# Layer-two sweep of a graph network: rows selected a group ahead, squares on ScalarE, compares between links

**Trace summary.** The page is one execution under the profiler, slowest core; times in us unless marked ns, Lnnn a source line. Parts: engine busy times, 40 slices in busy tenths (PEclk is TensorE's granted clock), DMA queues, the critical chain, the costliest instruction groups (busy, mean ns, idle before and its releaser), DMA issues.

```text
span 3201.2 us, 78965 instructions
## 1 busy us (share of the span) xinstructions
PE 2690.4 (84%) x26124; PEld 2292.3 (72%) x26125; DVE 2422.8 (76%) x5321; ACT 1684.5 (53%) x3594; POOL 1641.9 (51%) x1586
## 2 busy tenths in 40 slices
PE   1659999996999999966688988998995788888885
PEld 0549999994888888863388888888984555555552
DVE  7767666655777777745588888888884899999995
ACT  0007777751555555503466666666662666666660
POOL 0007777762666666600255555555550466666661
PEclk9979999998999999988978888778786899999998
DMA  3003222112222111106811111111112222222220
GB/s 146 0 9 83 54 35 38 35 26 56 45 46 48 38 33 33 29 11 283 324 30 30 30 30 30 29 30 30 29 22 82 67 80 82 85 85 85 83 71 3
DMA packets 126766, 191.04 MB, mean 60 GB/s; under 512 B 44644, under 2 KB 103484, under 8 KB 122984
## 3 DMA queue, kind: packets, MB, share of 16 engines
q1 hardware_dynamic: 85032, 175.91, 17.8%
q0 software_dynamic: 41664, 14.30, 4.8%
HBM read 140.63 MB, written 49.47 MB: 59 GB/s over the span
## 4 chain that ended last, share of the span: by engine, by line
PE 39%; DVE 29%; issue 12%; POOL 8%; DMA 8%; DVEq 2%; ACT 2%; SPq 0%; POOLq 0%; ACTq 0%
PE acc L1624 20%; PE acc L1604 14%; POOL rows L676 8%; DVE rows L1528 4%; DVE big L1518 4%; DMA rows<-x_table,gather_row 4%; DVE edge_keys L1497 3%; DMA t_table<-big 3%; DVE big L1536 2%; DVE h_row L1055 1%; ACT msg L798 1%; DVE select L1193 1%; PE acc L1795 1%; PE acc L1771 1%; DVE rows L1070 1%
## 5 line engine op out<-in xcount | busy, mean ns | idle before, releaser
L1624 PE MATMUL acc<-big 128*128 128x144 bf16 (+1 forms) x10044 | 982.4, 267 | 52.6 <-DVE big L1015 36.4
L1624 PEld LDWEIGHTS acc<-big 128*128 128x128 bf16 x10044 | 879.9, 111 | 134.8 <-DVE big L1015 37.6
L738 ACT ACTIVATE node_work<-count,edge_keys 128x128 bf16<-128x128 f32 x2418 | 725.6, 387 | 35.4 <-PE acc L1604 15.5
L1604 PE MATMUL acc<-select,hot_lane 128*128 128x32 f32 (+2 forms) x4836 | 627.2, 291 | 109.8 <-DVE select L1193 109.5
L1604 PEld LDWEIGHTS acc<-select,hot_lane 128*128 128x128 f32 x4836 | 612.2, 208 | 127.5 <-issue 126.0
L676 POOL DMA_INDIRECT rows<-t_table,gather_row x496 | 469.1, 946 | 377.3 <-DVE select L1193 224.2
L676 POOL DMA_INDIRECT rows<-h_table,src_node x434 | 411.5, 948 | 243.6 <-issue 114.9
L676 POOL DMA_INDIRECT rows<-x_table,gather_row x372 | 360.5, 969 | 308.5 <-DMA x_table<-xc 194.8
L744 ACT ACTIVATE hot_lane<-node_work 128x1664 f32<-128x1664 bf16 x186 | 296.0, 1592 | 421.6 <-PE acc L1604 419.4
L1604 PE MATMUL acc<-big,edge_keys 128*128 128x400 bf16 x2418 | 430.8, 333 | 73.8 <-POOL edge_keys L712 73.8
L1035 DVE TENSOR_TENSOR big<-acc,hot_window 128x432 f32<-128x432 f32 (+2 forms) x496 | 294.1, 604 | 226.2 <-PE acc L1624 214.0
(11 more groups left out here) (329 smaller groups left out, 3265.1 us busy)
## 6 DMA issues: line engine op xcount, KB each, us to landing
t_table<-big SPq DMA_DIRECT2D x25, 1840.0 KB, 6.5
hot_lane<-near_rows SPq DMA_DIRECT2D x62, 416.0 KB, 4.3
hot_lane<-window_rows SPq DMA_DIRECT2D x62, 416.0 KB, 3.8
big<-lane_rows SPq DMA_DIRECT2D x62, 224.0 KB, 3.3
big<-lane_rows SPq DMA_DIRECT2D x62, 192.0 KB, 3.3
big<-lane_rows SPq DMA_DIRECT2D x62, 160.0 KB, 3.2
big<-rel_rows SPq DMA_DIRECT2D x62, 160.0 KB, 3.3
rows<-t_table,gather_row POOLq DMA_INDIRECT x496, 2.4
```

The lines of the kernel that those rows point to most:

```text
L738: last = nc.scalar.activation(lane_far[:, k * P:(k + 1) * P], count[:, 0:P], ACT.Abs, scale=-1.0, bias=dst_key[:, bass.ds(g * G + k, 1)])
L1604: return M.matmul(to, lanes, mv, start=False, stop=False, skip_group_check=True)
L1624: last = M.matmul(to[:, k - k0, :], hot_T[ph][s][c][:, k * P:(k + 1) * P], x_part[ph][i][:, c * XW[ph]:(c + 1) * XW[ph]], start=(c == 0 an ...
```

**Timings so far.**

| what | value |
|---|---|
| median of three runs | 3214.81 us (3210.95 to 3215.55) |
| the profiled execution | 3203.0 us, span 3201.2 us |
| PE, DVE, ACT, POOL busy over the whole span | 84%, 76%, 53%, 51% |
| 1800 to 1900 us (inside the sweep): PE, DVE, ACT, POOL busy | 90.34, 83.60, 63.78, 57.60 us |
| granted clock of TensorE in that stretch | 0.82 |

**Reference program.**

```python
h_tan = log_map_zero(h_hyper, c)
msg_tan = jnp.einsum('ei,eio->eo', h_tan[src], rel_weight[etype])
msg_tan = msg_tan + rel_emb[etype]
msg = exp_map_zero(msg_tan, c)      # tanh(sqrt(c) n) * v / (sqrt(c) n), n = norm of v
...
lam = 2.0 / (1.0 - c * jnp.sum(msg * msg, axis=-1) + EPS)
wl = w * lam
numer = jax.ops.segment_sum(wl[:, None] * msg, dst, num_segments=N)
denom = jax.ops.segment_sum(wl, dst, num_segments=N) + EPS
```

**Modification.** On TensorE, layer two's order becomes: relation rows of g+1, source rows of g+2, scatter of g. ScalarE squares the messages. On VectorE, own rows of g+1 are split around the sum of squares, and the compares for g+2 go one by one between the links of the norm chain; two links of it become fused instructions. The wide fallback path is changed alike and does not run here.

```diff
             def hyperbolic(g, s, i):
 
+                act.wait_ge(s_roww, NSW * (g + 1))
+                act.wait_ge(s_landed["l2"][s], 16 * (G - ON_CHIP["l2"]) * (i + 1))
+                nc.scalar.activation(sq_e[:, :, :], rows[:, s, :, 0:D], ACT.Square).then_inc(s_sq, 1)
                 act.wait_ge(s_norm, g + 1)
...
-            NORM_STEPS = 11
+            STEPS = 8
+
+            def step(g, n, ins, filler=None):
 
                 ins.then_inc(s_step["l2"], 1)
-                dve.wait_ge(s_step["l2"], NORM_STEPS * g + n)
+                if filler is not None and has_next(g, 2):
+                    filler()
+                dve.wait_ge(s_step["l2"], STEPS * g + n)
 
+            def square_sums(g):
+
+                dve.wait_ge(s_sq, g + 1)
+                step(g, 1, V.reduce_sum(col["ss"][:, :], sq_e[:, :, :], AX_X))
+                V.tensor_scalar(col["ssc"][:, :], col["ss"][:, :], MIN_NORM, None, ALU.max).then_inc(s_norm, 1)
+
+            def scaled(s, g, i):
 
                 v = rows[:, s, :, 0:D]
+                if has_next(g, 2):
+                    lanes_free("l2", g + 2, s, i + 1)
                 dve.wait_ge(s_tanh, 2 * g + 2)
+                step(g, 2, V.reciprocal(col["rz"][:, :], col["z"][:, :]), lambda: src_chunk("l2", s, 0))
+                step(g, 3, V.tensor_tensor(col["u"][:, :], col["t"][:, :], col["rz"][:, :], ALU.mult), lambda: src_chunk("l2", s, 1))
+                step(g, 4, V.scalar_tensor_tensor(col["a"][:, :], col["u"][:, :], -C, col["u"][:, :], ALU.mult, ALU.mult),
+                     lambda: src_chunk("l2", s, 2))
+                step(g, 5, V.tensor_tensor(col["a"][:, :], col["a"][:, :], col["ss"][:, :], ALU.mult), lambda: rel_chunk(s, 0))
+                step(g, 6, V.tensor_scalar(col["q"][:, :], col["a"][:, :], 1.0 + EPS, None, ALU.add),
+                     lambda: rel_chunk(s, 1).then_inc(s_hotT["l2"], 1))
+                step(g, 7, V.reciprocal(col["q"][:, :], col["q"][:, :]), lambda: own_column("l2", g + 2, s))
+                V.tensor_scalar(msg[:, s, :, D], col["q"][:, :], 2.0, None, ALU.mult)
+                step(g, 8, V.scalar_tensor_tensor(col["f"][:, :], col["q"][:, :], 2.0, col["u"][:, :], ALU.mult, ALU.mult))
+                V.tensor_tensor(msg[:, s, :, 0:D], v, bc(col["f"], D), ALU.mult).then_inc(s_msg, 1)
...
                     if ph == "l2":
-                        squares(s, g)
+                        if has_next(g):
+                            keep(ph, g + 1, 1 - s, 0)
+                        square_sums(g)
+                        if has_next(g):
+                            keep(ph, g + 1, 1 - s, 1)
+                            own_row(ph, g + 1, 1 - s, 0)
+                            own_row(ph, g + 1, 1 - s, 1)
                         if near_path and not_first(g):
                             add_group(ph, g - 1, 1 - s, off)
-                        prepare(g, s, i)
-                        scaled(s, g)
+                        scaled(s, g, i)
...
-                    if has_next(g):
-                        on_chip(ph, g + 1, 1 - s)
+                    ahead(g, s)
...
+                def ahead(g, s):
+
+                    if ph != "l2":
+                        if has_next(g):
+                            on_chip(ph, g + 1, 1 - s)
+                        return
+                    if has_next(g):
+                        relation_rows(g + 1, 1 - s)
+                    if has_next(g, 2):
+                        on_chip(ph, g + 2, s)
```

More of the change, by code:

```diff
@@ L385, in build @@
         s_roww = sem("message_on_chip_ready")
+        s_msg = sem("scaled_message_ready")
+        s_sq = sem("message_squares_ready")
         s_evac = {ph: sem(f"group_sums_added_{ph}") for ph in ("l1a", "l1b", "l2")}
@@ L976, in hot_of @@
                                        keys[:, :, None].to_broadcast([P, G, n]), ALU.is_equal)
-            NORM_STEPS = 11
-            def norm_step(g, n, ins):
+            STEPS = 8
+            def step(g, n, ins, filler=None):
                 ins.then_inc(s_step["l2"], 1)
-                dve.wait_ge(s_step["l2"], NORM_STEPS * g + n)
-            def squares(s, g):
-                v = rows[:, s, :, 0:D]
-                norm_step(g, 1, V.tensor_tensor(sq_e[:, :, :], v, v, ALU.mult))
-                norm_step(g, 2, V.reduce_sum(col["ss"][:, :], sq_e[:, :, :], AX_X))
-                V.tensor_scalar(col["ssc"][:, :], col["ss"][:, :], MIN_NORM, None, ALU.max).then_inc(s_norm, 1)
@@ L992, in scaled @@
-            def scaled(s, g):
-                v = rows[:, s, :, 0:D]
-                dve.wait_ge(s_tanh, 2 * g + 2)
[L996 to L1004, removed]
@@ L1006, in lanes_hot @@
-            def lanes_hot(ph, g, s, i):
-                n = ON_CHIP[ph]
+                if filler is not None and has_next(g, 2):
[6 more added lines that the diff above has]
+            def scaled(s, g, i):
+                v = rows[:, s, :, 0:D]
+                if has_next(g, 2):
+                    lanes_free("l2", g + 2, s, i + 1)
+                dve.wait_ge(s_tanh, 2 * g + 2)
+                step(g, 2, V.reciprocal(col["rz"][:, :], col["z"][:, :]), lambda: src_chunk("l2", s, 0))
[9 more added lines that the diff above has]
+                V.tensor_tensor(msg[:, s, :, 0:D], v, bc(col["f"], D), ALU.mult).then_inc(s_msg, 1)
@@ L1009, in lanes_hot, with src_chunk, rel_chunk, lanes_free @@
+            def src_chunk(ph, s, c):
+                return V.tensor_scalar(hot_T[ph][s][c], lane_row[ph][s], part_c[:, c:c + 1], None, ALU.is_equal)
+            def rel_chunk(s, c):
+                return V.tensor_scalar(hot_R[s][c], rel_row[s], part_r[:, c:c + 1], None, ALU.is_equal)
+            def lanes_free(ph, g, s, i):
                 dve.wait_ge(s_lrow[ph][s], 16 * (i + 1))
@@ L1011, in lanes_hot, with own_column @@
                     dve.wait_ge(s_allw[ph], NS[ph] * (g - 1))
[L1012 to L1015, removed]
                 if ph == "l2":
                     dve.wait_ge(s_rrow[s], 16 * (i + 1))
-                    for c in range(RC):
-                        last = V.tensor_scalar(hot_R[s][c], rel_row[s], part_r[:, c:c + 1], None, ALU.is_equal)
-                last.then_inc(s_hotT[ph], 1)
+                    if later(g):
+                        dve.wait_ge(s_allr, NSW * (g - 1))
+            def own_column(ph, g, s):
+                n = ON_CHIP[ph]
                 if later(g):
@@ L1025, in lanes_hot @@
                                 ).then_inc(s_hotw[ph], 1)
+            def lanes_hot(ph, g, s, i):
+                lanes_free(ph, g, s, i)
+                for c in range(CHUNKS):
+                    last = src_chunk(ph, s, c)
+                if ph == "l2":
+                    for c in range(RC):
+                        last = rel_chunk(s, c)
+                last.then_inc(s_hotT[ph], 1)
+                own_column(ph, g, s)
             def keep(ph, g, s, j):
@@ L1176, in group @@
                         own_messages(g, s)
-                    dve.wait_ge(s_landed[ph][s], 16 * (G - on) * (i + 1))
                     if ph == "l2":
-                        squares(s, g)
+                        if has_next(g):
[5 more added lines that the diff above has]
+                            own_row(ph, g + 1, 1 - s, 1)
                         if near_path and not_first(g):
                             add_group(ph, g - 1, 1 - s, off)
-                        prepare(g, s, i)
-                        scaled(s, g)
+                        scaled(s, g, i)
                         val = msg[:, s, :, :]
                     else:
+                        dve.wait_ge(s_landed[ph][s], 16 * (G - on) * (i + 1))
                         dve.wait_ge(s_row[ph], NS[ph] * (g + 1))
@@ L1191, in group @@
                         hot_of(blocks, 2, dst_blk[:, at(g)]).then_inc(s_blk[ph], 1)
+                        if ph == "l2":
+                            dve.wait_ge(s_msg, g + 1)
                         dve.wait_ge(s_blk[ph], g + 1)
@@ L1627, in on_chip @@
                     last.then_inc(s_allw[ph], 1)
-                if ph == "l2":
-                    relation_rows(g, s)
             def relation_rows(g, s):
@@ L1712, in all_blocks_group @@
                     add(acc_flat[1], zeros_b[:, 0:P], zeros_b[:, 0:WIN_B * FS]).then_inc(s_used[ph], 1)
+                def ahead(g, s):
[7 more added lines that the diff above has]
+                        on_chip(ph, g + 2, s)
                 def sweep(group):
                     on_chip(ph, 0, 0)
+                    if ph == "l2":
+                        relation_rows(0, 0)
+                        on_chip(ph, 1, 1)
                     pairs(pe, group, tail=2)
```

**Effect.** Faster: a run takes 3.7% less time than it did.

The changed kernel takes 3095.35 us (median of four runs, 3094.74 to 3096.53) against 3215.18 us before; the ratio is 0.9628, 95% interval 0.9611 to 0.9645.

The account below looks back on a forecast made before the run. VectorE's program was taken as the sweep's floor. Per group, 1.65 us removed less 0.15 and 0.7 us of new waits gave 0.8, up to 1.5, taken as 1.0; over 62 groups about 63 us, so 3150 us, range 3100 to 3190.

Parts of the forecast that it names:

- The early selection removes 1.04 us a group: Layer-two sweep: VectorE's own-row products wait 1.04 us a group for TensorE's selection; running it a group ahead removes that.
- VectorE's program is the floor: Layer-two sweep: a stretch between messages without the selection wait still took 12.55 us, so VectorE's program bounds a group.
- The compares fill about 0.25 us of gaps between seven links: VectorE's norm chain: compares placed between links fill gaps, saving about 0.25 us a group for seven links.
- New waits of 0.15 and 0.7 us: VectorE waiting for ScalarE, a group: 0.15 us for squares, about 0.7 us for square root and tanh with table loads.
- Net: Layer-two sweep: 1.65 - 0.15 - 0.7 = 0.8 us a group, up to 1.5 without the table wait; taken as 1.0.
- The way to the slower side: TensorE's selection before the scatter delays sums at the lower clock; VectorE waits about 2 us a group, about 3240 us; slower 0.05.
- My reason for the clock, less idle time: TensorE in the sweep: less idle, it should keep the higher clock level more often and stay just under VectorE.

**Why the prediction had the direction right and the size too small.**

The kernel went from 3215.18 to 3095.35 us, 120 us less, where 63 us were forecast. The main cause is TensorE's early selection: with TensorE's new order alone the kernel took 3140.13 us against 3217.58 us, 77 us less, and VectorE's wait for the selection, 1.04 us a group, was gone. The remainder is VectorE's own program, which sets the time of a group (the pace) once that wait is away. A link below is one of the small dependent VectorE instructions that turn a group's norms into its scale factors.

- *The early selection removes 1.04 us a group.* Right: the pace fell by 1.09 us (13.33 to 12.24) with that order alone. But 1.04 us was a mean of two cases, which the forecast did not tell apart. In the kernel before, of the 38 groups between 1700 and 2200 us, the 9 whose 45 selection matmuls took about 3.0 us had no wait, and the 27 in which they took over 4.3 us waited 1.4 us on average (the other two: 4.1 us and 0.13 us). Two neighbouring groups show it, the selection (L1624) and VectorE's products with it (L1035):

```profile
1880.04 4.82 PE L1624 MATMUL acc<-big 128*128 128x144 bf16 x45
...
1883.60 0.61 DVE L1035 TENSOR_TENSOR big<-acc,hot_window 128x432 f32<-128x432 f32 x1 [0.97 <-PE acc L1624]
...
1884.90 0.46 DVE L1035 TENSOR_TENSOR big<-acc,hot_window 128x288 f32<-128x288 f32 x1 [0.69 <-PE acc L1624]
...
1892.41 2.98 PE L1624 MATMUL acc<-big 128*128 128x144 bf16 x45
...
1896.95 0.96 DVE L1035 TENSOR_TENSOR big<-acc,hot_window 128x432 f32<-128x432 f32 x2
```

The granted clock was 0.60 over the first of these selections, a stretch with parts at 1.2 and at 2.4 GHz, and 1.00 (2.4 GHz) over the second. So what the early selection took off VectorE's path is a selection slowed by the lower clock.
- *VectorE's program is the floor.* Right. With TensorE's new order alone VectorE waits for TensorE nowhere. What the rest of the change is worth hangs on that: with the changed VectorE and ScalarE programs under TensorE's old order the kernel took 3283.39 us, 66 us more than before, and VectorE waited 4.0 us a group, because the new order of VectorE asks for the selected rows earlier. The two halves of the change are thus no sum; the VectorE half is worth about 45 us behind the early selection (3140 to 3095) and costs 66 us without it.
- *The compares fill about 0.25 us of gaps between seven links, and nothing else on VectorE gets shorter.* This is the step that failed. VectorE's busy time a group fell from 10.97 us (new TensorE order alone) to 9.68 us, of which the squares are 0.375 us. So links, compares and the new order of VectorE gave 0.92 us of busy time, and gaps and small waits another 0.44 us: 1.36 us in place of 0.25 us. Two parts make it up. The forecast put the shorter chain (a wait left out, two behind other work) and the new place of the own-row products at nothing: with squares and compares both put back they still gave 0.59 us a group, the kernel took 3103.31 us, 37 us less than with TensorE's order alone. And of the compares between links it counted the gaps alone, about 0.25 us; with the compares put back in one block the gaps came to 0.21 us, but VectorE's busy time rose by 0.56 us a group, so the move is worth 0.77 us. A link with a wait behind it takes 0.21 us from start to start; in the changed kernel the next compare starts 0.08 us after a link's start, so about half of the link's 0.17 us is overlapped too.
- *New waits of 0.15 and 0.7 us.* The larger is right: 0.67 us for the tanh, and I foresaw its cause, the table load behind the square. The smaller was to be VectorE's wait for ScalarE's squares; the sum of squares has 0.0 us of idle time in front of it. Another wait of 0.30 us arose, ahead of the first own-row product, which now follows VectorE's own last message sum. That the sum of the new waits came near the forecast, 0.97 against 0.85 us, is in that part luck. What I did not draw from the table load is that the squares' move then does not pay: with the squares back on VectorE alone the kernel took 3085.99 us, 9 us less than the changed one.
- *Net.* Forecast 1.65 - 0.85 = 0.8 us, taken as 1.0; measured 1.09 + 1.29 + 0.44 - 0.97 = 1.85 us a group, against a pace that fell by 1.84 us. Over 62 groups that is 114 us; the traced execution of the kernel before was 12 us faster than its median, so the paces show less than the 120 us of the times.
- *The way to the slower side: the selection two groups ahead, now in front of the scatter, delays the sums, and VectorE waits about 2 us a group.* It did not: the addition of the last group's sums has 0.0 us of idle time in front of it. TensorE's granted clock in the sweep rose from 0.80 to 0.96 (1700 to 2200 us), and with a scatter of 3.04 us the sums were there in time. My reason for the clock, less idle time, is not what the rows show: TensorE was busy 447.45 of 500 us before and 432.27 after. Its waits came to lie elsewhere: before, up to 3.0 us ahead of the scatter, after, up to 2.2 us ahead of the selection. Since VectorE waits for TensorE in neither the changed kernel nor the one with the new order alone (clock 0.88), the clock did not set those times.

On links, the Trainium skill's page VectorE: DVE Perf Modes, section "The DRAIN you can't avoid", says that leaving out the semaphores between chained instructions gains nothing; it also says that "a next op that is not held starts earlier". The trace does not bear out the first, and is in line with the second: 0.21 us from start to start with a wait between, 0.08 us without, and with one wait gone and another moved behind an independent instruction, the same number of instructions, from the first link to the operand of the scatter, took 2.27 us in place of 2.62. The measurement decides here.

**What to carry to other kernels.**

Find first what the busiest engine waits for, and in which groups: a mean wait can be a long one at the lower clock and none at the higher. Here the new program of VectorE paid only with that wait gone and cost 66 us with it in place, since it also took away the work that had covered the wait; a shorter program with that work left in place was not tried. A chain of small dependent instructions costs each link's whole length plus the gap, so independent work between links gains the overlap as well, if that work was not already covering another engine's answer. Before moving a step to ScalarE, see in the timeline whether a table load now falls behind it.

**What the runs showed of the hardware.**

- A small VectorE instruction of 0.17 us lets an independent one start after 0.08 us; followed by a wait for its result, the next starts after 0.21 us.
- VectorE's wait for its own last result cost 0.30 us a group ahead of the own-row product, and 0.08 us ahead of the squares that stood in the same place (3.6 us in 44). The first has more semaphores to wait for; whether that is the reason was not tried.
- A table load took 1283 ns and the function behind it started 0.01 us later (1881.38 + 1.28 to 1882.67). The Trainium skill's page ScalarE: Activation LUTs, section "What ACT_TABLE_LOAD costs", gives 1283 ns for the load, which the trace repeats, and another 1.38 us of drain for each switch, of which this timeline shows nothing.
- TensorE's granted clock was higher (0.96 against 0.80 of 2.4 GHz) with a smaller busy share (86% against 89%). What made the difference was not isolated.
